# VectorE's step in another order in a two-convolution residual block

## The diff under test

VectorE's instructions are put in another order. In a step, make_outer goes ahead of add_totals, and the operations that turn the second weights into integers and their sums go behind add_totals, ahead of q. In make_front p is made between q and the first pair of rows. In first_difference the sum goes ahead of the difference and waits only for the first outer row's two parts; in inner_rows d goes ahead of s.

```diff
--- before.py
+++ after.py
@@ -717,14 +717,24 @@
                 v = [rows_of(v_rows[:, k * N:(k + 1) * N]) for k in range(M)]
                 at_least(v_ready, g * PAIRS)
                 stt(q_rows[:, :], slot(p, -1, WINO - 1), -4.0, slot(p, 1, WINO + 1)).then_inc(qp_ready, 1)
-                dve.wait_ge(qp_ready, g * 2 + 1)
-                at_least(lo_ready[0], g)
-                nc.vector.tensor_tensor(v[0], q_of(2), q_of(1), ALU.add)
-                nc.vector.tensor_tensor(v[1], q_of(2), q_of(1), ALU.subtract).then_inc(v_ready, 1)
-                if between is not None:
+
+                def first_pair():
+                    dve.wait_ge(qp_ready, g * 2 + 1)
+                    at_least(lo_ready[0], g)
+                    nc.vector.tensor_tensor(v[0], q_of(2), q_of(1), ALU.add)
+                    nc.vector.tensor_tensor(v[1], q_of(2), q_of(1), ALU.subtract).then_inc(v_ready, 1)
+
+                def make_p():
+                    nc.vector.tensor_tensor(p_rows[:, :].rearrange("c (i f) -> c i f", f=2 * W), two_of_four(p, 0, 2),
+                                            two_of_four(p, 0, 0), ALU.subtract).then_inc(qp_ready, 1)
+
+                if between is None:
+                    first_pair()
+                    make_p()
+                else:
+                    make_p()
+                    first_pair()
                     between()
-                nc.vector.tensor_tensor(p_rows[:, :].rearrange("c (i f) -> c i f", f=2 * W), two_of_four(p, 0, 2),
-                                        two_of_four(p, 0, 0), ALU.subtract).then_inc(qp_ready, 1)
                 dve.wait_ge(qp_ready, g * 2 + 2)
                 at_least(lo_ready[1], g)
                 stt(v[2], p_of(0), 2.0, p_of(1))
@@ -748,11 +758,12 @@
 
             def first_difference(g, b):
 
-                at_least(outer_rows_ready, g * OR)
+                at_least(outer_rows_ready, g * OR - 2 if not (isinstance(g, int) and g == 0) else 0)
                 dve.wait_ge(m_copied, g * 2 + 1)
                 dve.wait_ge(m_done, g * QUAD + 2)
+                nc.vector.tensor_tensor(s, grouped(m1[:, :]), m2[b], ALU.add).then_inc(sums_ready, 1)
+                at_least(outer_rows_ready, g * OR)
                 nc.vector.tensor_tensor(d, grouped(m1[:, :]), m2[b], ALU.subtract).then_inc(sums_ready, 1)
-                nc.vector.tensor_tensor(s, grouped(m1[:, :]), m2[b], ALU.add).then_inc(sums_ready, 1)
 
             def second_difference(g, b):
 
@@ -775,13 +786,14 @@
                 dve.wait_ge(sums_ready, g * SR + 4)
                 row(g, p, b, 2, M_BANK[b][3], 4.0, s1, rows_ready)
 
+                dve.wait_ge(rows_ready, g * RR + GROUPS)
+                stt(d, m3_banks[b], 8.0, d).then_inc(sums_ready, 1)
                 dve.wait_ge(rows_ready, g * RR + RR)
                 stt(s, m4[b], 1.0, s).then_inc(sums_ready, 1)
-                stt(d, m3_banks[b], 8.0, d).then_inc(sums_ready, 1)
 
             def outer_row(g, p, b, j):
                 dve.wait_ge(outer_done, g * OD + (j + 1))
-                dve.wait_ge(sums_ready, g * SR + (SR - 1 + j))
+                dve.wait_ge(sums_ready, g * SR + SR)
                 row(g, p, b, (0, 3)[j], M_BANK[b][QUAD + j], 1.0, (s1, d1)[j], outer_rows_ready)
 
             def add_totals(g, b, phase, last=False):
@@ -797,14 +809,16 @@
                 nc.vector.tensor_scalar(minus_shift[:, phase:phase + 1], tiny[:, 13:14], -1.0 / ((H - WINO) * W), None,
                                         ALU.mult).then_inc(shift_ready, 1)
 
-            def step(g, p, b, phase, first=False, last=False, input_ready=None):
+            def step(g, p, b, phase, first=False, last=False, input_ready=None, extra=None):
                 first_difference(g, b)
                 second_difference(g, b)
                 inner_rows(g, p, b)
+                if not last:
+                    make_outer(g + 1)
                 if not first and not last:
                     add_totals(g - 1, 1 - b, phase)
-                if not last:
-                    make_outer(g + 1)
+                if extra is not None:
+                    extra()
                 if input_ready is not None:
                     input_ready()
                     make_front(g + 2, p + 2, lambda: outer_row(g, p, b, 0))
@@ -845,10 +859,31 @@
                                         ALU.mult, ALU.add).then_inc(affine_ready, 1)
 
 
-            def phase1(n, b, lot, first=False):
+            def phase1(n, b, lot, first=False, extra=None):
                 def x_ready():
                     dve.wait_ge(x_landed[b], lot * 16 + 16)
-                step(n, n, b, 0, first, input_ready=x_ready)
+                step(n, n, b, 0, first, input_ready=x_ready, extra=extra)
+
+
+            def clip_w2():
+                dve.wait_ge(w_landed[1], 16)
+                link(clip_taps(1))
+
+            def round_w2():
+                link(round_taps(1))
+
+            def integer_w2():
+                integer_taps(1).then_inc(w_int_ready[1], 1)
+
+            def sum_w2(n):
+                def one():
+                    if n == 0:
+                        dve.wait_ge(w_int_ready[1], 1)
+                    if n < SUM_OPS - 1:
+                        link(sum_taps(1, n))
+                    else:
+                        sum_taps(1, n).then_inc(w_int_ready[1], 1)
+                return one
 
             dve.wait_ge(w_landed[0], 16)
             link(clip_taps(0))
@@ -868,20 +903,11 @@
             find_shift(0, 0)
             lo_direct(1, 1)
             phase1(0, 0, 0, first=True)
-
-            dve.wait_ge(w_landed[1], 16)
-            link(clip_taps(1))
-            phase1(1, 1, 1)
-            link(round_taps(1))
-            phase1(2, 0, 1)
-            integer_taps(1).then_inc(w_int_ready[1], 1)
-            dve.wait_ge(w_int_ready[1], 1)
-            for n in range(3, EXPLICIT):
-                phase1(n, n % 2, n // 2 + n % 2)
-                if n - 3 < SUM_OPS - 1:
-                    link(sum_taps(1, n - 3))
-                if n - 3 == SUM_OPS - 1:
-                    sum_taps(1, n - 3).then_inc(w_int_ready[1], 1)
+            phase1(1, 1, 1, extra=clip_w2)
+            phase1(2, 0, 1, extra=round_w2)
+            phase1(3, 1, 2, extra=integer_w2)
+            for n in range(4, EXPLICIT):
+                phase1(n, n % 2, n // 2 + n % 2, extra=sum_w2(n - 4))
             with dve.Fori(EXPLICIT // 2, (IMAGES - 2) // 2) as i:
                 for b in range(2):
                     phase1(i * 2 + b, b, i + b)
```

## What the kernel has to compute

```python
out = conv3x3(x, lsq_quantize(w1, alpha1))      # x: 32 x 128 x 56 x 56, fp32; 3-bit integer weights times alpha
out = relu(batchnorm(out, gamma1, beta1))       # mean and variance over all images and pixels
out = conv3x3(out, lsq_quantize(w2, alpha2))
out = relu(batchnorm(out, gamma2, beta2) + x)
```

## Where the time went without the edit

| | before |
|---|---|
| median of 3 | 1482.79 us (1482.79 to 1482.8) |
| profiled execution, its own time | 1483.09 us |
| its span | 1480.8 us |
| VectorE busy | 1191.5 us (80%) |
| TensorE matmuls busy | 1106.9 us (75%) |
| ScalarE busy | 849.8 us (57%) |
| GpSimd busy | 466.4 us (31%) |
| one step of phase 1, from one q operation (268.39 us) to the next (285.61 us) | 17.22 us |

### One profiled run, no edit

One profiled execution on the slowest core, in us unless ns is written; L12 is line 12 of the kernel. 1 busy time (PEld: TensorE's weight loads), 2 busy tenths in 40 slices (PEclk: granted clock), 3 DMA queues, 4 the chain that ended last, 5 costly groups with the idle time before them and its releaser, 6 DMA issues.

```text
span 1480.8 us, 22063 instructions
## 1 busy us (share of the span) xinstructions
PE 1106.9 (75%) x6954; PEld 1051.7 (71%) x6954; DVE 1191.5 (80%) x2074; ACT 849.8 (57%) x1135; POOL 466.4 (31%) x219
## 2 busy tenths in 40 slices
PE   5989999999999999599999999999999400000000
PEld 4888889999999999599999999999999400000000
DVE  7999999999999997799999999999999742322324
ACT  2545555655565654677777777777777432322224
POOL 2344443444333343244333444433344100000000
PEclk9999999999999999799999999999999855555555
DMA  4344444445552210012244445554230699999999
GB/s 176 117 175 173 174 173 174 173 184 201 195 201 87 100 74 1 1 74 101 87 173 174 173 178 201 193 202 180 87 130 0 275 429 430 430 429 430 430 429 405
DMA packets 28103, 296.89 MB, mean 200 GB/s; under 512 B 3888, under 2 KB 3888, under 8 KB 4784
## 3 DMA queue, kind: packets, MB, share of 16 engines
q1 hardware_dynamic: 22608, 245.25, 41.9%
q10 hardware_dynamic: 5472, 51.38, 8.2%
HBM read 174.59 MB, written 122.03 MB: 200 GB/s over the span
## 4 chain that ended last, share of the span: by engine, by line
DVE 43%; DMA 18%; PE 10%; issue 10%; DVEq 3%; ACT 2%; POOL 0%; POOLq 0%; ACTq 0%
DMA slots<-conv_spill 11%; DVE slots L769 10%; DVE q_rows L701 9%; PE conv_psum L947 8%; DVE v_rows L738 4%; DVE p_rows L726 4%; DMA out<-slots 4%; DVE d_lo L742 4%; DMA xbuf<-in_x 3%; DVE conv_psum L761 3%; DVE d L701 2%; PE conv_psum L998 2%; DVE v_rows L701 2%; DVE slots L928 1%; DVEq L769 1%
## 5 line engine op out<-in xcount | busy, mean ns | idle before, releaser
L457 POOL TENSOR_TENSOR v_lo<-v_rows,v_hi 128x1120 fp32r<-128x1120 f32 x192 | 463.9, 2444 | 686.0 <-DVE d_lo L742 615.3
L947 PE MATMUL conv_psum<-v_hi,w1T 128*128 128x284 f32 x1152 | 311.2, 299 | 22.9 <-DVE slots L769 17.0
L947 PE MATMUL conv_psum<-v_hi,w2T 128*128 128x284 f32 x1152 | 307.9, 296 | 7.4 <-DVE slots L769 6.5
L947 PE MATMUL conv_psum<-v_lo,w1T 128*128 128x284 f32 x1152 | 307.3, 296 | 0.0
L947 PE MATMUL conv_psum<-v_lo,w2T 128*128 128x284 f32 x1152 | 305.6, 295 | 0.0
L947 PEld LDWEIGHTS conv_psum<-v_hi,w1T 128*128 128x128 f32 x1152 | 218.8, 190 | 32.3 <-issue 25.1
L561 ACT ACTIVATE squares<-slots,minus_shift 128x1120 bf16 (+3 forms) x192 | 223.6, 1164 | 28.8 <-DVE slots L769 15.1
L518 ACT CAST v_hi<-v_rows 128x1120 fp32r<-128x1120 f32 x192 | 213.2, 1134 | 25.9 <-PE conv_psum L947 18.7
L947 PEld LDWEIGHTS conv_psum<-v_hi,w2T 128*128 128x128 f32 x1152 | 218.0, 189 | 13.7 <-issue 12.5
L998 PE MATMUL conv_psum<-d_hi,w2T 128*128 128x456 f32 (+1 forms) x576 | 213.5, 371 | 13.5 <-DVE d_lo L742 8.5
L928 DVE SCALAR_TENSOR_TENSOR slots<-slots,affine,xbuf 128x3136 f32<-128x3136 f32 (+1 forms) x30 | 97.4, 3265 | 151.9 <-DMA slots<-conv_spill 147.2
(11 more groups left out here) (78 smaller groups left out, 1503.4 us busy)
## 6 DMA issues: line engine op xcount, KB each, us to landing
conv_spill<-slots SPq DMA_DIRECT2D x44, 1568.0 KB, 6.1
slots<-conv_spill SPq DMA_DIRECT2D x44, 1568.0 KB, 10.5
slots<-in_x SPq DMA_DIRECT2D x31, 1568.0 KB, 8.9
out<-slots ACTq DMA_DIRECT2D x30, 1568.0 KB, 11.7
xbuf<-in_x SPq DMA_DIRECT2D x28, 1568.0 KB, 53.0
xbuf_w<-in_x SPq DMA_DIRECT2D x4, 1568.0 KB, 52.4
out<-slots ACTq DMA_DIRECT2D x4, 784.0 KB, 10.5
slots<-in_L_conv_w SPq DMA_DIRECT2D x2, 576.0 KB, 9.7
```

The lines of the kernel that those rows point to most:

```text
L457: nc.gpsimd.tensor_tensor(pair_window(1, k), pair_rows(k), pair_window(0, k).bitcast(F32), ALU.subtract).then_inc(lo_ready[k], 1)
L947: last = nc.tensor.matmul(bank_run(M_BANK[b][k] + grp, G_TILES), w[:, M_WEIGHT[k] + kw, :], run(v_plane[half][k // 2], r0, r0 + G_TILES, k ...
```

## Measured

Faster: a run takes 1.7% less time than it did.

The kernel after takes 1457.69 us (1456.87 to 1458.36), the kernel before 1482.79 us: a ratio of 0.9831, 95% interval 0.9814 to 0.9848. The forecast was 1461 us in a range of 1455 to 1474 us.

A forecast was written before the change was run, and what follows sets the result against it. VectorE and TensorE were taken to hold each other; four savings, together 0.48 us, bring VectorE's loop to 16.74 us, leaving TensorE's 16.80 us: 0.35 to 0.42 us less over some 60 steps, 21 to 25 us, so 1461 us, range 1455 to 1474.

The forecast's parts named there:

- TensorE alone needs 16.80 us: In a steady step, TensorE's own work takes about 16.80 us, so a step becomes about 16.8 us.
- VectorE and TensorE hold each other: In steady steps second_difference waits for TensorE's fourth product, which waits for VectorE's last outer row; TensorE loses about 0.42 us.
- p between q and the first pair frees 0.24 us: In make_front, p between q and the first pair frees about 0.12 us, and as much between p and the second pair.
- d first saves 0.11 us: In inner_rows, the eighth multiple of d no longer waits for the last row's accumulator, saving 0.11 us a step.
- the totals in q's wait 0.13 us: On VectorE, the totals, 0.13 us from the next operation's start, slip into q's 0.30 us wait.
- The weights' operations only move: The operations on the second weights change place on VectorE; no gain was counted for them.
- 0.35 to 0.42 us in each of 60 steps: The step's predicted saving, from 17.22 us to about 16.8 us, over some 60 steps 21 to 25 us.
- Sums ahead of differences gives nothing: In first_difference, the sum going first gains nothing more, because second_difference waits for TensorE anyway.
- ScalarE's evacuation as the way to end slower: Totals come about 1.15 us later, delaying evacuation; if the sixth product waits 0.6 us each step, 1495 us; slower 0.06.

## Review

### Why the time came out in the range, and which steps were wrong

**The main cause.** The gain of 25.1 us has two parts. Each one alone against the kernel before: the reorderings in the step took 19.7 us off (1463.06 us), the new place of the second weights' operations 8.4 us (1474.34 us). They overlap by 3 us. Of the reorderings p between q and the first pair carries most, as neither pair now has to wait for the operation just ahead of it: with the old order (q, first pair, row, p) put back alone the kernel took 1470.28 us, 12.6 us more. The weights' operations gain because they no longer run beside GpSimd, which had held a sum for 2.30 us instead of 0.55 us.

**TensorE alone needs 16.80 us: right. VectorE and TensorE hold each other: incomplete.** With GpSimd's work shortened the steps went to 16.82 us with TensorE gapless. But the kernel after stands at 16.91 us, and what holds it there is a third engine that the forecast left out, GpSimd. The rows below show that it held the kernel before too.

**p between q and the first pair frees 0.24 us: right.** The pairs, each waiting for the operation just ahead of it, started 2.53 us behind q and 1.36 us behind p; now p starts 2.41 us behind q and the first pair 1.24 us behind p. With the old order put back, the step grew from 16.91 to 17.15 us.

**d first saves 0.11 us, the totals in q's wait 0.13 us: wrong, these two terms were mis-sized.** With the row sums in the old order (s ahead of d) the kernel took 1457.37 us, nothing more. With the totals ahead of make_outer, the rows for the last two products, it took 1460.3 us, 0.07 us a step. GpSimd is the reason. make_outer and the totals take two inputs from the on-chip buffer, and while one of GpSimd's low parts runs they are held until it ends. GpSimd's loop waits for lo_direct, VectorE's low part for the direct rows (d_lo), then needs 7.1 us for its three operations. lo_direct, make_outer and GpSimd's three operations in one step before:

```profile
275.63 1.15 DVE L742 TENSOR_TENSOR d_lo<-slots,d_hi 128x952 fp32r<-128x952 f32 x1
284.00 1.31 DVE L738 TENSOR_TENSOR v_rows<-q_rows 128x1120 f32<-128x1120 f32 x1
276.93 7.12 POOL L457 TENSOR_TENSOR v_lo<-v_rows,v_hi 128x1120 fp32r<-128x1120 f32 x3 [10.12 <-DVE d_lo L742]
```

And lo_direct after, ahead of the make_outer that ends at 287.85 + 1.48 = 289.33:

```profile
279.72 1.15 DVE L752 TENSOR_TENSOR d_lo<-slots,d_hi 128x952 fp32r<-128x952 f32 x1
```

Taking make_outer's own 1.31 us from its end, its work begins 7.15 us behind the end of lo_direct in the later steps of phase 1 of the kernel after and of every version in which it goes first, but for the one with GpSimd's work cut; with the totals first, theirs (0.16 us) begins at 7.15 us too. So it did in the kernel before: its totals took 0.19 to 0.23 us in the later steps of phase 1, not 0.16 us, and their own work began 7.15 us behind lo_direct, 0.13 us ahead of GpSimd's end, as that of make_outer after. GpSimd thus held every one of these steps before the change, by about 0.05 us, and make_outer came just behind, at 7.22 us. So of what was saved ahead of it 0.07 us counted, and 0.07 + 0.24 = 0.31 us is nearly all of the step's gain of 0.32 us. One step of the kernel after adds up as 7.15 + 1.31 + 0.31 (to q) + 8.13 (q to the end of lo_direct) = 16.90 us. That GpSimd does it was tested: with 1.1 us less of its work (5.98 for 7.12 us) and VectorE's order untouched, make_outer went from 1.49 to 1.31 us, the step of phase 1 from 16.91 to 16.82 us and the kernel from 1457.69 to 1446.34 us. That GpSimd held the kernel before is read from the rows alone; no run shortened its work there.

The Trainium skill, page "SBUF — State Buffer", section "Who interferes with whom", says that a VectorE instruction with two SBUF inputs contends with a GpSimd instruction that reads SBUF, and that the second one to come is blocked for the whole of the first. The trace agrees, with the number: 1.49 us for 1.31 us here, 2.30 us for 0.55 us at the sums.

**The weights' operations only move: wrong.** This was the largest miss, 8.4 us alone and 5.4 us on top of the reorderings. A sum in bf16 takes 2.30 us in the old place and 0.55 us in the new one, because the old one lies just behind lo_direct, where GpSimd has started. The clip took 2.51 us against 0.81 us, the rounding 2.50 against 0.75 us, the conversion to integers 4.58 against 2.84 us. That it is GpSimd and not the place was seen with the reorderings kept and the weights' operations back in the old place: there a sum took 0.56 us in the one step in which GpSimd started late, and 2.31 to 2.33 us in the others. The hold is a wait and not a slower rate: with the sums put between the first and the second difference, 1.3 us later in GpSimd's operation, a sum took 1.02 us, and in both places it ended 0.42 us behind GpSimd's end. The forecast rested on rows of the later steps; the rows of these operations in the trace of the kernel before show 2.3 us for 384 elements where p needs 1.32 us for 1120.

So the forecast, 3.3 us above the measured time, was near for a wrong sum, which is partly luck: 0.35 to 0.42 us in each of 60 steps was 0.32 us in phase 1 and 0.27 us in phase 2, and the weights made up for it.

**Sums ahead of differences gives nothing: the rows agree, not tested alone.** The first of these operations starts 0.32 us earlier behind the last outer row, and the wait ahead of the second difference grew by as much, from 0.35 to 0.68 us.

**ScalarE's evacuation as the way to end slower: the mechanism exists, it did not bind.** The totals come about 1.3 us later behind the second difference (5.65 us for 4.37 us; 1.15 us were forecast) and ScalarE's slack is used up, but TensorE shows no wait for it in the later steps. With the weights' operations in their old places it did: with only those put back, TensorE waited 0.75 to 1.01 us for ScalarE in the early steps with a held sum, as in this row of that version's timeline:

```profile
161.97 0.40 PE L981 MATMUL conv_psum<-v_hi,w1T 128*128 128x284 f32 x1 [1.01 <-ACT slots L537]
```

**What stays open.** In phase 2 the step alternates between 16.92 and 17.03 us in the kernel after, with 0.10 us more ahead of every second q; with the weights' operations in the old places it is 16.93 us throughout, and every version that has them in the new place alternates. That is 1.5 us, in a phase in which the two kernels' steps have the same operations. No run tells why.

### What to carry to other kernels

Before an operation is moved, look what the other engines do at its old and its new place, and compare the durations of one instruction across its occurrences: a wait for GpSimd is written into the instruction's own duration and shows in no list of waits. On an engine that is never idle put independent work between an operation and the reader of its result; two such places were worth 0.24 us a step here, three quarters of what the step gained. When two engines hold each other, look for a third one before summing up the gains, even one that is idle for much of the step: here GpSimd's 7.1 us between lo_direct and make_outer, which held the step before the change and after it.

### What the runs showed of the hardware

- VectorE operations with two inputs in the on-chip buffer were held until a running GpSimd operation ended: if the 0.55 (0.56) or 1.31 us that the operation needs by itself are taken from its end, its work began 0.13 to 0.14 us ahead of the end that the trace shows for GpSimd in four kernels (171.88 and 172.01 us before, 288.02 and 288.15 after, 162.50 and 162.63 with the sums between the two differences, 151.73 and 151.87 with the weights' operations back in the old place). The one-input clip and rounding of fp32 weights took three times as long beside GpSimd (2.51 for 0.81 us, 2.50 for 0.75 us). Operations with one input in PSUM were not held: outer rows took 0.44 to 0.45 us with GpSimd busy and idle alike.
- It goes both ways: in the kernel before, GpSimd's next operation behind a held sum took 2.73 us, against a median of 2.40 us.
- A VectorE operation that needs no fresh result started 0.07 to 0.09 us before the one ahead ended; the pairs that wait on q or p just ahead of them, 0.03 to 0.04 us after. q, which waits for make_outer, started 0.30 us behind its end in the loops of the kernel before, and 0.10 us behind it in the unrolled early steps.
